# Node sums by a stationary one-hot matrix with messages in two halves, and expert results added into the output tensor

## The edit

Messages are rounded into fp32r by the relu itself (msg_hi), and VectorE computes the remainder max(sum, 0) - msg_hi into msg_lo. The one-hot matrix, now fp32r, is stationary, and both halves move over it, 256 columns each, so the sums of a window come out with nodes on partitions. ScalarE copies them to SBUF (copy_window), TensorE turns them with two transposes (turn_window), and VectorE adds them to hT one group later than before. The table of results in DRAM is gone: the residual rows are written to the output itself, the slot results are added into it, and rows past the end are dropped by a bounds check. Buffers move in SBUF to make room.

```diff
--- before.py
+++ after.py
@@ -96,7 +96,6 @@
         node_table = nc.dram_tensor("node_table", [NODES, DIM], F32).ap()
         token_table = nc.dram_tensor("token_table", [NODES, DIM], F32).ap()
         split_table = nc.dram_tensor("split_table", [EXPERTS, P, 2 * W_COLS], F32).ap()
-        acc_table = nc.dram_tensor("acc_table", [NODES + P, DIM], F32).ap()
 
 
         def next_offset():
@@ -129,7 +128,6 @@
         xg_work = view(work, 1536, 2, GT, DIM)
         xg = [xg_work[:, 0], xg_work[:, 1]]
         msg = view(work, 4608, 2, GT, DIM)
-        onehot = view(work, 7680, 2, GT, P)
 
         table_stage = view(work, 1536, 2, CHUNK_TILES, DIM)
         w_natural = view(work, 6144, 8, DIM)
@@ -161,6 +159,10 @@
         hidT_hi = nc.alloc_sbuf_tensor_at("hidT_hi", [P, HIDDEN // P, P], F32R, offset=work_offset + 4 * 6144)
         hidT_lo = nc.alloc_sbuf_tensor_at("hidT_lo", [P, HIDDEN // P, P], F32R, offset=work_offset + 4 * 7168)
 
+        onehot = nc.alloc_sbuf_tensor_at("onehot", [P, 2, GT, P], F32R, offset=work_offset + 4 * 7680)
+        msg_lo = nc.alloc_sbuf_tensor_at("msg_lo", [P, 2, GT, DIM], F32R, offset=work_offset + 4 * 4608)
+        msg_hi = sb("msg_hi", [P, GT, DIM], F32R)
+        agg = view(wts, 5120, DIM)
         early = wts[:, 5376:]
         dst_i = early[0:GROUPS, 0:GROUP].bitcast(I32)
         dst_f = early[0:GROUPS, 768:768 + GROUP]
@@ -186,7 +188,7 @@
         wpT = sb("wpT", [P, HALVES, DIM])
         wr = sb("wr", [P, HALVES, EXPERTS])
         br = sb("br", [P, EXPERTS])
-        b_edge = sb("b_edge", [P, DIM])
+        b_edge = view(work, 8192, DIM)
         cvec = sb("cvec", [P, 5, HALVES])
         B1, B2, GAMMA, BETA, BPROJ = range(5)
         eps1 = sb("eps1", [P, 1])
@@ -210,7 +212,7 @@
         eq = sb("eq", [P, HALVES, TILE])
         rq = sb("rq", [P, HALVES, TILE])
         rk = sb("rk", [P, DIM])
-        ctxT = sb("ctxT", [P, HALVES, P])
+        ctxT = view(early, 4992, HALVES, P)
         ctx_m = sb("ctx_m", [P, HALVES, P])
         ksum_m = sb("ksum_m", [P, HALVES, P])
         attn_w = sb("attn_w", [P, HALVES, DIM])
...
@@ -429,17 +432,29 @@
                 last.then_inc(e_ready, 1)
 
         def aggregate(pe, n, u, fresh=False):
-            b = bank[5]
             if not fresh:
+                pe.wait_ge(agg_copied, n)
                 pe.wait_ge(agg_read, n)
             pe.wait_ge(onehot_ready, n + 1)
             for j in range(GT):
                 if j % 2 == 0:
-                    pe.wait_ge(msg_ready, PAIRS * n + j // 2 + 1)
-                for h in range(HALVES):
-                    last = nc.tensor.matmul(b[:, h * P:(h + 1) * P], msg[:, u, j, h * P:(h + 1) * P], onehot[:, u, j],
-                                            start=(j == 0 and h == 0), stop=(j == GT - 1), skip_group_check=True)
+                    pe.wait_ge(low_ready, PAIRS * n + j // 2 + 1)
+                for m, rows in enumerate((msg_hi[:, j], msg_lo[:, u, j])):
+                    last = nc.tensor.matmul(bank[5][:, 0:DIM], onehot[:, u, j], rows, start=(j == 0 and m == 0),
+                                            stop=(j == GT - 1 and m == 1))
             last.then_inc(agg_ready, 1)
+
+        def turn_window(pe, n):
+            pe.wait_ge(agg_copied, n + 1)
+            pe.wait_ge(agg_read, n)
+            for h in range(HALVES):
+                last = nc.tensor.transpose(bank[5][:, DIM + h * P:DIM + (h + 1) * P], agg[:, h * P:(h + 1) * P], ident[:])
+            last.then_inc(agg_T, 1)
+
+        def copy_window(act, n):
+            act.wait_ge(agg_ready, n + 1)
+            act.wait_ge(agg_T, n)
+            nc.scalar.copy(agg, bank[5][:, 0:DIM]).then_inc(agg_copied, 1)
 
         def copy_edges(act, n, u, fresh, alone=0):
             act.wait_ge(eaT_ps, n + 1)
@@ -450,8 +465,16 @@
         def relu_messages(act, n, u):
             for q in range(PAIRS):
                 act.wait_ge(sums_done, PAIRS * n + q + 1)
-                nc.scalar.activation(msg[:, u, 2 * q:2 * q + 2], msg[:, u, 2 * q:2 * q + 2], ACT.Relu
+                act.wait_ge(agg_ready, n)
+                nc.scalar.activation(msg_hi[:, 2 * q:2 * q + 2], msg[:, u, 2 * q:2 * q + 2], ACT.Relu
                                      ).then_inc(msg_ready, 1)
+
+        def low_messages(dve, n, u):
+            for q in range(PAIRS):
+                dve.wait_ge(msg_ready, PAIRS * n + q + 1)
+                nc.vector.scalar_tensor_tensor(out=msg_lo[:, u, 2 * q:2 * q + 2], in0=msg[:, u, 2 * q:2 * q + 2], scalar=0.0,
+                                               in1=msg_hi[:, 2 * q:2 * q + 2].bitcast(F32), op0=ALU.max,
+                                               op1=ALU.subtract).then_inc(low_ready, 1)
 
         def mark_window(dve, g, u):
             nc.vector.tensor_tensor(onehot[:, u], iota_f[:].unsqueeze(1).to_broadcast([P, GT, P]),
@@ -467,12 +490,12 @@
                                         xg[b][:, 2 * q:2 * q + 2], ALU.add).then_inc(sums_done, 1)
 
         def add_window(dve, n, start, mixed, fresh=False):
-            dve.wait_ge(agg_ready, n + 1)
+            dve.wait_ge(agg_T, n + 1)
             if not fresh:
                 dve.wait_ge(agg_read, n)
             dve.wait_ge(mx_h, mixed)
             w = hT[:, :, bass.ds(start, WINDOW)]
-            nc.vector.tensor_tensor(w, bank[5][:, 0:HALVES * P].rearrange("p (h c) -> p h c", h=HALVES),
+            nc.vector.tensor_tensor(w, bank[5][:, DIM:2 * DIM].rearrange("p (h c) -> p h c", h=HALVES),
                                     w, ALU.add).then_inc(agg_read, 1)
 
         def mixed_by(n):
@@ -588,16 +611,15 @@
             with sp.Else():
                 sp.nop()
 
-            sp.wait_ge(edges_done, 2)
+            sp.wait_ge(edges_done, 1)
             load_biases(sp, 0)
             sp.wait_ge(ao_ps, 2 * COL_CHUNKS)
             load_biases(sp, 1)
 
-            sp.dma_start(acc_table[NODES:NODES + P, :], ek[:]).then_inc(trash_stored, 16)
 
             def store_rows(c, u):
                 sp.wait_ge(x1_ready, 3 * c + 3)
-                for d, s in node_rows(acc_table, xs[:, bass.ds(c * CHUNK_TILES, CHUNK_TILES)], c):
+                for d, s in node_rows(out, xs[:, bass.ds(c * CHUNK_TILES, CHUNK_TILES)], c):
                     sp.dma_start(d, s).then_inc(x1_stored, 16)
                 sp.wait_ge(tk_ready, c + 1)
                 for d, s in node_rows(token_table, xn_cur[:, u], c):
@@ -639,10 +661,6 @@
                 sp.wait_ge(acc_in, 16 * SLOTS)
             with sp.Else():
                 sp.nop()
-            sp.dma_start(out.rearrange("n d -> (n d)").rearrange("(r c) -> r c", r=80),
-                         acc_table[0:NODES, :].rearrange("n d -> (n d)").rearrange("(r c) -> r c", r=80)
-                         ).then_inc(out_in, 16)
-            sp.wait_ge(out_in, 16)
 
 
         @block.gpsimd
...
@@ -756,8 +773,9 @@
                 pool.wait_ge(row_ready, j + 1)
                 pool.wait_ge(y_w, j + 1)
                 pool.sem_inc(pool_passed, 1)
-                pool.indirect_dma_start(out=acc_table, out_offset=bass.IndirectOffsetOnAxis(ap=rowc[:, u:u + 1], axis=0),
-                                        in_=ys[:, b], in_offset=None, compute_op=ALU.add).then_inc(acc_in, 16)
+                pool.indirect_dma_start(out=out, out_offset=bass.IndirectOffsetOnAxis(ap=rowc[:, u:u + 1], axis=0),
+                                        in_=ys[:, b], in_offset=None, bounds_check=NODES - 1, oob_is_err=False,
+                                        compute_op=ALU.add).then_inc(acc_in, 16)
 
             for k in range(TOKS):
                 fetch(k, 0, k, True)
@@ -889,6 +907,8 @@
             for n in range(GROUPS):
                 if n + 1 < GROUPS:
                     transpose_group(n + 1)
+                if n >= 2:
+                    turn_window(pe, n - 2)
                 embed_edges(pe, n, n % 2, n == 0)
                 if n == 2 * TILES:
                     context_transpose()
@@ -906,8 +926,10 @@
                     attn_den((n - DEN0) // 2)
                 if n >= DEN0 + 3 and (n - DEN0 - 3) % 2 == 0:
                     attn_out((n - DEN0 - 3) // 2)
+            turn_window(pe, GROUPS - 2)
             aggregate(pe, GROUPS - 1, (GROUPS - 1) % 2)
             attn_out(COL_CHUNKS - 1)
+            turn_window(pe, GROUPS - 1)
             again = pe.value_load(miss_i[0:1, 0:1], min_val=0, max_val=1)
             with pe.If(again > 0):
                 pe.wait_ge(pass_tables, 3)
...
@@ -1211,8 +1234,11 @@
                 if n >= DEN0 + 4 and (n - DEN0 - 4) % 2 == 0:
                     attn_bias((n - DEN0 - 4) // 2)
                 relu_messages(act, n, n % 2)
+                if n >= 1:
+                    copy_window(act, n - 1)
                 if n % 2 == 0 and n >= 2:
                     round_high(act, (n - 2) // 2)
+            copy_window(act, GROUPS - 1)
             attn_bias(COL_CHUNKS - 1)
             again = act.value_load(miss_i[0:1, 0:1], min_val=0, max_val=1)
```

(30 more changed lines are left out.)

## The program it belongs to

```python
xn = layernorm(x)
e = edge_attr @ W_edge + b_edge                  # 50000 x 256
msg = relu(xn[src] + e)
agg = segment_sum(msg, dst, 3125)                # 3125 x 256
h = (1 + eps) * xn + agg                         # then an MLP and a batch norm
x = x + gnn(h) + attention(xn)
x = x + sum over 2 experts of weight * mlp_expert(layernorm(x))
```

## Where the time went without the edit

| | us |
|---|---|
| median of 3 runs | 1284.32 |
| lowest to highest | 1279.7 to 1286.13 |
| profiled execution, its own time | 1292.31 |
| its span from first to last instruction | 1290.5 |
| PE busy in the span | 1049.2 |
| DVE busy | 645.7 |
| POOL busy | 614.0 |
| ACT busy | 492.9 |

### Its profile

The page is one execution under the profiler, slowest core; times in us unless marked ns, Lnnn a source line. Parts: engine busy times, 40 slices in busy tenths (PEclk is TensorE's granted clock), DMA queues, the critical chain, the costliest instruction groups (busy, mean ns, idle before and its releaser), DMA issues. The chain is left out here.

```text
span 1290.5 us, 19865 instructions
## 1 busy us (share of the span) xinstructions
PE 1049.2 (81%) x6152; PEld 895.3 (69%) x6153; DVE 645.7 (50%) x1195; ACT 492.9 (38%) x912; POOL 614.0 (48%) x655
## 2 busy tenths in 40 slices
PE   0559798887878988887988995846999999999993
PEld 0448677776766776766767753745888888888893
DVE  6424435343424444333767714765565556565561
ACT  2424334343423443432443444510444444444441
POOL 4556555655555655564757302126243335335341
PEclk9779989987888998978989997557999999999997
DMA  9636656555646464668746210560134553553524
GB/s 197 204 93 229 195 176 208 176 207 157 211 159 207 160 213 157 218 183 261 243 152 225 97 45 20 176 263 20 26 71 149 185 184 77 155 182 59 170 38 113
DMA packets 86497, 202.09 MB, mean 157 GB/s; under 512 B 17965, under 2 KB 51467, under 8 KB 85338
## 3 DMA queue, kind: packets, MB, share of 16 engines
q1 hardware_dynamic: 55626, 134.51, 30.5%
q0 software_dynamic: 28896, 64.87, 19.1%
q10 hardware_dynamic: 1904, 1.84, 0.6%
HBM read 151.06 MB, written 53.30 MB: 158 GB/s over the span
## 5 line engine op out<-in xcount | busy, mean ns | idle before, releaser
L688 POOL DMA_INDIRECT work<-node_table,srcT x396 | 402.5, 1016 | 283.5 <-DVE work L465 160.0
L440 PE MATMUL banks<-work 128*128 128x128 f32 x1584 | 213.9, 292 | 54.1 <-issue 30.0
L440 PEld LDWEIGHTS banks<-work 128*128 128x128 f32 x1584 | 206.5, 207 | 65.1 <-issue 35.6
L427 PE MATMUL banks<-w_edge,eaT 128*128 128x256 f32 x792 | 205.9, 406 | 21.6 <-issue 17.9
L427 PEld LDWEIGHTS banks<-w_edge,eaT 128*128 128x128 f32 x792 | 155.6, 204 | 55.6 <-issue 37.1
L453 ACT ACTIVATE work<-work 128x512 f32<-128x512 f32 x198 | 121.1, 630 | 151.3 <-DVE work L465 126.9
L1074 PE MATMUL banks<-wsplit,hidT_hi 128*128 x832 | 156.0, 288 | 1.7 <-DVE hidT_lo L1724 1.7
L448 ACT COPY eaT<-banks 128x768 f32<-128x768 f32 x66 | 52.5, 796 | 274.2 <-remote 216.1
L465 DVE TENSOR_TENSOR work<-banks,work 128x512 f32<-128x512 f32 x198 | 125.7, 680 | 30.9 <-remote 17.5
L1050 PE MATMUL banks<-wsplit,xeT_hi 128*128 x416 | 136.0, 409 | 2.7 <-DVE xeT_lo L1731 2.7
L475 DVE TENSOR_TENSOR hT<-banks,hT 128x256 f32 x66 | 27.6, 418 | 211.6 <-remote 168.9
(11 more groups left out here) (216 smaller groups left out, 1425.9 us busy)
## 6 DMA issues: line engine op xcount, KB each, us to landing
wsplit<-split_table SPq DMA_DIRECT2D x8, 4096.0 KB, 15.4
work<-in_edge_attr SPq DMA_DIRECT2D x65, 384.0 KB
wts<-in_L_ffn_W SPq DMA_DIRECT2D x32, 512.0 KB
split_table<-raw_hi SPq DMA_DIRECT2D x32, 512.0 KB
split_table<-raw_lo SPq DMA_DIRECT2D x32, 512.0 KB
work<-node_table,srcT POOLq DMA_INDIRECT x396
xs<-in_x SPq DMA_DIRECT2D x10, 560.0 KB
wts<-in_L_ffn_b SPq DMA_DIRECT2D x8, 512.0 KB
```

The source lines that it names most:

```text
L427: last = nc.tensor.matmul(b[:, k * DIM:(k + 1) * DIM], eaT[:, u, 2 * q + k], w_edge[:], start=True, stop=True)
L440: last = nc.tensor.matmul(b[:, h * P:(h + 1) * P], msg[:, u, j, h * P:(h + 1) * P], onehot[:, u, j], start=(j == 0 and h == 0), stop=(j == ...
L688: pool.indirect_dma_start(out=xg[n % NB][0:rows, j], out_offset=None, in_=node_table, in_offset=bass.IndirectOffsetOnAxis(ap=srcT[0:rows, ...
```

## Forecast, written ahead of the run

TensorE, the busiest engine in the edge groups (about 0.8), was taken as the bound. 35 us from 50 groups plus 12.5 us at the end, about 48 us less, gave 1236 us, range 1198 to 1274.

## On the chip

Change in run time: +1.2%.

The changed kernel takes 1306.61 us (median of 16 runs, 1288.68 to 1315.43), the kernel before 1284.04 us in the same comparison: ratio 1.0125, 95% interval [1.0086, 1.0164]. It was forecast 48 us faster and is slower: by 16 us going by the ratio, by 23 us going by the medians. The profiled execution took 1307.73 us, its span is 1305.9 us.

What follows compares the result with a forecast made beforehand.

Steps and rivals of the forecast that it cites:

- 1.13 us a group less on TensorE, 74 us if all of it counted: Node sums, 66 edge groups: matmuls from 2.84 to 1.44 us a group, two added turnings cost 0.27 us.
- 1.44 us: Node sums: estimated time of a group's twelve fp32r matmuls of 256 columns, from 24 expert-stage products taking 2.88 us.
- 0.7 us for each of 50 groups: First fifty edge groups: the part of TensorE's 1.13 us saving counted as gained, 35 us in all.
- In the first fifty groups VectorE has room.: Edge groups, VectorE busy 0.38 to 0.46: the added subtractions, 124 us over all groups, were taken to fit there.
- strongest way to be wrong: Edge groups: subtractions ahead of the adds that release gathers lengthen each group 1.2 us net, giving 1351 us; slower: 0.08.
- In the last 15 groups no gain.: Last 15 or so edge groups: VectorE goes from 0.73 busy to over 0.9, so no gain counted.
- The turning waits for the relus and the copy.: Edge groups, TensorE: turning ahead of the next embedding waits; with gather waits, a reason to count only 0.7 us.
- 12.5 us at the end, all on the path.: Kernel's end: removing the copy into the output saves everything from its issue at 1278.0 to span end at 1290.5.

## Looking back

### Why the prediction was wrong

The prediction was 1236 us, 48 us faster, with 0.87 for faster; the change came out slower by 1.25% [0.86%, 1.64%].

**The main cause, which the sum lacked: a place in VectorE's order.** The node sums of a group may start only when VectorE has added the window of the group just before it into hT; sums and turned window lie in one bank of PSUM, the memory that TensorE writes its results to. In the kernel before, that add was done as soon as the sums had arrived. In the changed kernel it comes after a turning, and VectorE, whose instructions the program puts in a fixed order, does it only behind the next tile's mixing step, three subtractions, the one-hot, a weights' remainder and an attention step. TensorE's wait for it rose from 23.7 to 94.9 us (41.4 to 77.3 in a second pair of traces), and all its idle time before the sums from 54.1 to 166.8 us (64.6 to 153.3). With this one add moved right behind the subtractions, all else as changed, the kernel took 1252.16 us, 0.9666 of the kernel before on its chip [0.9552, 0.9781]; the changed kernel stood at 1.0125 [1.0086, 1.0164] and, measured again, at 1.0198 [1.0101, 1.0295]. Moved the other way, behind the next three adds, it stood at 1.1399 [1.1308, 1.149]. The same work in three orders spans 17% of the kernel's time. How much of that goes through the single buffer of msg_hi, which makes the next relus wait for late sums (222.9 us), stays open: no run had a second buffer.

The Trainium skill, page "PSUM — Partial Sum Buffer", section "PSUM bank collisions raise a hardware error", says to guard PSUM by bank and partition quadrant rather than by address. The sums' wait for VectorE's read of other columns of their bank keeps to that rule; a kernel without the wait, or with the turned window in another bank, was not tried, so no run here shows what either does.

**"1.13 us a group less on TensorE, 74 us if all of it counted."** The work did shrink, though by less: the sums' matmuls and the turnings together took 42.5 us less, 0.64 us a group. The twelve new matmuls of a group took 1.8 us at the full granted clock and 2.9 us at half of it, where 1.44 us were estimated. That 0.7 us for each of 50 groups would reach the path was the step that failed: it took the busy share of TensorE for its bound, and did not ask what the sums wait for. A share of 0.8 is not a full engine, and the rest of the time were waits between engines, which the change lengthened by more than the work it saved (112.7 us more ahead of the sums in the first pair of traces). With the add early the total comes near the forecast, 0.9666 of 1284 being 1241 us against 1236, but that is in part luck, since the end of the kernel gave less than was counted.

**"In the first fifty groups VectorE has room."** True as a share (0.52 to 0.57 in the changed kernel) and no answer: what counted was what stands ahead of one short add in the queue, not how full the queue is. The prediction's strongest way to be wrong, subtractions that hold up the gathers by 1.2 us net a group (79 us), named the right engine, but the waits point to another victim: GpSimd's wait for VectorE's adds rose only from 160.0 to 179.5 us. The volume of the subtractions is not the cause: with the same VectorE work (761.1 against 763.5 us) the kernel with the early add was faster than the kernel before.

**"In the last 15 groups no gain."** Perhaps too low: from the first gather of group 50 to that of group 65 it took 149.6 us before and 140.2 after (145.3 and 142.9 in the second pair of traces), so a group gained 0.2 to 0.6 us, with VectorE busy for 0.91 of the time from 630 to 710 us. Two pairs of single executions do not settle the size.

**"The turning waits for the relus and the copy."** Counted as a small loss, and it is one: with the turning behind the embedding the kernel came to 0.9974 [0.9927, 1.002], 20 to 29 us better than the change. It is the second cause. With the add early TensorE idled 74.0 us ahead of the turnings, against 24.1 in the change, so this wait has grown there; both moves in one kernel were not tried, and how far the two gains add up is not known.

**"12.5 us at the end, all on the path."** Over-sized. The forecast took all time from the issue of the copy on as gained, but without the copy the kernel still ended 8.7 us after its last scatter-add, where the copy had been issued 4.9 us after it. From the last scatter-add to the end of the span 17.4 us became 8.7, so 8.7 us are gained; with the output part alone the kernel before came to 0.9974 [0.9924, 1.0024], which neither shows nor excludes that gain.

### What to carry to other kernels

When work moves between engines, list for each engine's queue what now stands ahead of every instruction that another engine waits for; the busy share does not tell it. A result that takes one more step (copy, turn, add) comes back later, so its consumer's place in the queue has to be chosen again, and a buffer that shares a PSUM bank with the next result, when the bank is guarded as a whole as here, puts that consumer on the producer's path. Moving one 0.42 us add earlier was worth more here (59 to 69 us) than the change had saved in matmuls (42.5 us).

### What the runs showed of the hardware

TensorE's results reached other engines later than its records end. In the changed kernel ScalarE's copy of the transposed edges (second fence) started at 409.90. By the program it waits for TensorE alone; its idle time ended by "remote", a release that the profile can't match to a recorded instruction, while the transposes before it (first fence) stand in the trace at 402.15 and 402.80:

```profile
402.15 0.82 PE L419 MATMUL banks<-ident,work 128*128 128x128 f32 x6
402.80 0.38 PE L833 MATMUL banks<-ident,xs 125*128 125x125 f32 x2
```

```profile
409.90 0.80 ACT L463 COPY eaT<-banks 128x768 f32<-128x768 f32 x1 [4.18 <-remote]
```

In the kernel before the window's add spent 168.9 us in 22 such waits.

The Trainium skill, page "Perfetto Trace Analysis", section "Tensor Engine Instruction (MATMUL, LD_WEIGHTS)", says that the end of a TensorE record is an estimate; these rows agree that it can't be taken for the moment of release, here by some 7 us (409.90 - 403.18). What holds the release up was not settled. Such waits of ScalarE and VectorE come to 402.5 us in the kernel before and to 87.8 in the changed one, so they do not explain why the change is slower; whether they set the pace of either was not tested. They also mean that TensorE's idle times above, the 8.20 us among them, may be shorter than the records make them.
